# Graph attention with residual and layer norm: x added by an accumulating DMA from GpSimd in place of a load and a VectorE pass

### What does this kernel compute?

```python
x, adj = normal((32, 512, 1024)), adjacency((32, 512, 512))      # float32, int32 0/1
Wh  = matmul(x, W)                                               # W: 1024 x 1024
e   = leaky_relu(Wh1 + Wh2)                                      # one number for each row and head
att = softmax(where(adj == 0, NEG_INF, e), axis=-1) * adj
out = elu(matmul(att, Wh))                                       # heads side by side
return layernorm(x + out, axis=-1)                               # eps 1e-5, no scale, no shift
```

### What does the change do?

`x_tile`, its load on SyncE and the pass `add_x` on VectorE are gone. GpSimd waits for the exponential and issues a DMA that reads 512 KB of x and adds it to the exponential in SBUF. VectorE's residual sum waits for that DMA. The -1 is left out: it shifts a whole row, and the norm subtracts the row's mean.

```diff
--- before.py
+++ after.py
@@ -50,7 +50,6 @@
 
         W_high = sb("W_high", [P, K, D], F32R)
         W_low = sb("W_low", [P, K, D], F32R)
-        x_tile = sb("x_tile", [P, T, D])
         xT_tile = sb("xT_tile", [P, 2, K, P])
         xT_high = sb("xT_high", [P, 2, K, P], F32R)
         xT_low = sb("xT_low", [P, 2, K, P], F32R)
@@ -106,7 +105,7 @@
 
         W_loaded = [sem(f"W_loaded{i}") for i in range(T)]
         a_loaded = sem("a_loaded")
-        x_loaded = [sem(f"x_loaded{t}") for t in range(T)]
+        x_added = [sem(f"x_added{t}") for t in range(T)]
         xT_loaded = [sem(f"xT_loaded{i}") for i in range(2)]
         adjT_loaded = [sem(f"adjT_loaded{t}") for t in range(T)]
         adj_loaded = [sem(f"adj_loaded{t}") for t in range(T)]
@@ -137,7 +136,6 @@
         z_ready = sem("z_ready")
         exp_ready = sem("exp_ready")
         below_ready = sem("below_ready")
-        residual_ready = sem("residual_ready")
         y_ready = sem("y_ready")
         mean_ready = sem("mean_ready")
         sq_ready = sem("sq_ready")
@@ -162,9 +160,6 @@
 
         @block.sync
         def _(sp):
-            def load_x(n, t):
-                sp.dma_start(x_tile[:, t, :], x_rows[n, :, :]).then_inc(x_loaded[t], 16)
-
             def load_xT(n, t):
                 sp.dma_start(xT_tile[:, t % 2, :, :], xT_rows[n, :, :, :]).then_inc(xT_loaded[t % 2], 16)
 
@@ -199,9 +194,6 @@
                     if t < 2 or not last:
                         sp.wait_ge(xT_low_ready, n + 1)
                         load_xT(n + 2, t)
-                    if not first:
-                        sp.wait_ge(residual_ready, n - T + 1)
-                    load_x(n, t)
                     if not last:
                         sp.wait_ge(adjT_low_ready, n + 1)
                         load_adjT(n + T, t)
@@ -401,16 +393,9 @@
                                         xT_high[:, t % 2, :, :].bitcast(F32),
                                         ALU.subtract).then_inc(xT_low_ready, 1)
 
-            def add_x(m, b, t, place=exp_place):
-
-                dve.wait_ge(exp_ready, m + 1)
-                dve.wait_ge(x_loaded[t], 16 * (b + 1))
-                nc.vector.scalar_tensor_tensor(place[t], place[t], -1.0, x_tile[:, t, :],
-                                               ALU.add, ALU.add).then_inc(residual_ready, 1)
-
-            def residual_sum(m, t, place=exp_place):
-
-                dve.wait_ge(residual_ready, m + 1)
+            def residual_sum(m, b, t, place=exp_place):
+
+                dve.wait_ge(x_added[t], 16 * (b + 1))
                 nc.vector.scalar_tensor_tensor(z[:, t, :], z[:, t, :], 0.0, place[t],
                                                ALU.max, ALU.add,
                                                accum_out=row_sum[:, t:t + 1]).then_inc(y_ready, 1)
@@ -515,8 +500,6 @@
             def batch(b, first, last):
                 for t in range(T):
                     n = T * b + t
-                    if not first:
-                        add_x(n - T, b - 1, t)
                     if t < T - 1 or not last:
                         split_x(n + 1, t + 1)
                     count_neighbours(b, n, t, first and t == 0)
@@ -529,7 +512,7 @@
                     if t == T - 1:
                         exponents(b, 0, first)
                     if not first:
-                        residual_sum(n - T, t)
+                        residual_sum(n - T, b - 1, t)
                     if t == T - 1:
                         scales(b, 0, first)
                     split_Wh(n, t, 1, False)
@@ -544,22 +527,17 @@
                 scale_rows(b, 1, 0, first)
                 exponents(b, 1, first)
                 scale_rows(b, 1, 1, first)
-                if last:
-                    add_x(m, b, 0, exp_place_last)
                 scale_rows(b, 2, 0, first)
                 scales(b, 1, first)
                 scale_rows(b, 2, 1, first)
                 if last:
-                    residual_sum(m, 0, exp_place_last)
+                    residual_sum(m, b, 0, exp_place_last)
                 scale_rows(b, 3, 0, first)
-                if last:
-                    add_x(m + 1, b, 1, exp_place_last)
                 scale_rows(b, 3, 1, first)
                 if last:
-                    residual_sum(m + 1, 1, exp_place_last)
+                    residual_sum(m + 1, b, 1, exp_place_last)
                     for t in range(2, T):
-                        add_x(m + t, b, t, exp_place_last)
-                        residual_sum(m + t, t, exp_place_last)
+                        residual_sum(m + t, b, t, exp_place_last)
 
             over_batches(dve, batch)
 
@@ -585,6 +563,10 @@
                 pool.tensor_tensor(bound[:, :, t:t + 1], bound[:, :, t:t + 1], neg_inf[:].unsqueeze(2), ALU.add)\
                     .then_inc(bound_ready, 1)
 
+            def add_x(m, t, place=exp_place):
+                pool.wait_ge(exp_ready, m + 1)
+                nc.gpsimd.dma_start(place[t], x_rows[m, :, :], accum_op=ALU.add).then_inc(x_added[t], 16)
+
             def inverse_std(m, t):
 
                 pool.wait_ge(sq_ready, m + 1)
@@ -603,11 +585,15 @@
             def batch(b, first, last):
                 for t in range(T):
                     n = T * b + t
+                    if not first:
+                        add_x(n - T, t)
                     row_bounds(n, t, first and t == 0)
                     if not first:
                         inverse_std(n - T, t)
 
             over_batches(pool, batch)
+            for t in range(T):
+                add_x(T * (B - 1) + t, t, exp_place_last)
             for t in range(T):
                 inverse_std(T * (B - 1) + t, t)
 
```

### What does the profiler show before the change?

How to read it: one execution, slowest core, us unless ns; L and a number is a source line. 1 busy time by engine, 2 the same in 40 slices (tenths; PEclk the granted TensorE clock), 3 DMA queues, 4 the chain that set the end, 5 groups by cost and what they waited for, 6 DMA issues and landing times.

```text
span 1903.7 us, 28079 instructions
## 1 busy us (share of the span) xinstructions
PE 1875.3 (99%) x8256; PEld 1540.7 (81%) x8256; DVE 1396.4 (73%) x2697; ACT 1005.1 (53%) x1513; POOL 296.6 (16%) x1034
## 2 busy tenths in 40 slices
PE   7999999999999999999999999999999999999996
PEld 6888888888888888888888888888888888888885
DVE  5677767777777777777777777777777767777776
ACT  4346554455544465544555445554446554455546
POOL 0011111111111111111111111111111111111112
PEclk9999999999999999999999999999999999999998
DMA  7344443344433444334444444443344443344422
GB/s 282 94 155 146 154 143 132 132 143 159 145 134 129 155 159 152 133 130 148 143 154 143 132 132 148 164 141 132 132 159 149 154 137 132 139 143 154 143 100 100
DMA packets 93477, 273.99 MB, mean 144 GB/s; under 512 B 10384, under 2 KB 10384, under 8 KB 93328
## 3 DMA queue, kind: packets, MB, share of 16 engines
q1 hardware_dynamic: 93456, 273.72, 42.6%
HBM read 206.57 MB, written 67.11 MB: 144 GB/s over the span
## 4 chain that ended last, share of the span: by engine, by line
PE 98%; DMA 1%; DVE 0%; ACT 0%; POOL 0%; SPq 0%; issue 0%; POOLq 0%; DVEq 0%
PE Wh_ps L229 25%; PE Wh_ps L231 24%; PE Wh_ps L230 24%; PE hp_ps L249 12%; PE hp_ps L247 12%; DMA elu_neg<-in_a 0%; PE wide_ps L281 0%; DVE W_low L493 0%; DMA z<-in_W 0%; POOL rstd L596 0%; POOL var_eps L594 0%; ACT z L316 0%; DVE xT_low L400 0%; DVE a_sum L499 0%; ACT a_sum L322 0%
## 5 line engine op out<-in xcount | busy, mean ns | idle before, releaser
L229 PE MATMUL Wh_ps<-W_high,xT_high 128*128 128x512 f32 x2048 | 802.8, 392 | 11.5 <-DVE xT_low L400 11.5
L230 PE MATMUL Wh_ps<-W_low,xT_high 128*128 128x512 f32 x2048 | 798.5, 390 | 0.0
L231 PE MATMUL Wh_ps<-W_high,xT_low 128*128 128x512 f32 x2048 | 798.4, 390 | 0.0
L229 PEld LDWEIGHTS Wh_ps<-W_high,xT_high 128*128 128x128 f32 x2048 | 385.4, 188 | 92.1 <-issue 8.8
L231 PEld LDWEIGHTS Wh_ps<-W_high,xT_low 128*128 128x128 f32 x2048 | 385.4, 188 | 80.9
L230 PEld LDWEIGHTS Wh_ps<-W_low,xT_high 128*128 128x128 f32 x2048 | 385.6, 188 | 79.1
L424 DVE TENSOR_TENSOR Wh_low<-Wh_ps,Wh_high 128x512 fp32r<-128x512 f32 x256 | 176.4, 689 | 305.7 <-ACT Wh_high L357 303.7
L249 PE MATMUL hp_ps<-Wh_low,adjT 128*128 128x512 f32 x1024 | 398.5, 389 | 0.1
L247 PE MATMUL hp_ps<-Wh_high,adjT 128*128 128x512 f32 x1024 | 398.3, 389 | 0.0
L357 ACT ACTIVATE Wh_high<-Wh_ps 128x512 fp32r<-128x512 f32 x256 | 150.9, 589 | 264.2 <-PE Wh_ps L231 264.2
L485 DVE TENSOR_TENSOR z<-hp_ps,att_scale 128x512 f32<-128x512 f32 x256 | 177.1, 692 | 151.8 <-PE hp_ps L249 147.6
(11 more groups left out here) (63 smaller groups left out, 1187.4 us busy)
## 6 DMA issues: line engine op xcount, KB each, us to landing
xT_tile<-in_xT SPq DMA_DIRECT2D x128, 512.0 KB, 4.8
x_tile<-in_x SPq DMA_DIRECT2D x128, 512.0 KB, 3.3
out<-z SPq DMA_DIRECT2D x128, 512.0 KB, 3.9
adjT_tile<-in_adjT SPq DMA_DIRECT2D x128, 256.0 KB, 2.6
adj_tile<-in_adj SPq DMA_DIRECT2D x128, 256.0 KB, 2.8
z<-in_W SPq DMA_DIRECT2D x8, 512.0 KB, 4.9
elu_neg<-in_a SPq DMA_DIRECT2D x1, 1024.0 KB, 8.8
```

The costliest lines, as they stand in the source:

```text
L229: nc.tensor.matmul(bank[:], high, W_high[:, k, cols], start=(k == 0), stop=False)
L230: nc.tensor.matmul(bank[:], high, W_low[:, k, cols], start=False, stop=False)
L231: return nc.tensor.matmul(bank[:], low, W_high[:, k, cols], start=False, stop=(k == K - 1))
```

### How long did it take before?

| | before |
|---|---|
| time, median of 3 | 1906.01 us (1905.89 to 1909.04) |
| profiled execution | 1905.46 us, its span 1903.7 us |
| TensorE matmul busy | 1875.3 us (99%), granted clock 0.996 |
| VectorE busy | 1396.4 us (73%) |
| ScalarE busy | 1005.1 us (53%) |
| GpSimd busy | 296.6 us (16%) |
| DMA, hardware queue | 273.72 MB, 42.6% of 16 engines |
| chain that ended last | TensorE 98%, DMA 1% |
| matmuls of W (L229, L230, L231) in the chain | 25%, 24%, 24% |
| matmuls of adjacency (L247, L249) in the chain | 12%, 12% |

### What happened to the run time?

Run time went up by 0.74%.

With the change the kernel takes 1921.57 us in the median of four runs (1916.96 to 1923.83), before it took 1906.3 us (1905.89 to 1909.04): the ratio is 1.0074, interval 1.0053 to 1.0095. It is slower by 0.7%. The profiled execution took 1916.96 us, the fastest of the four, with a span of 1915.2 us against 1903.7 us.

The account below looks back on a forecast made before the run. TensorE was taken as the bound, with the chain of waits on it for 98% of the span. 1906 + 43 for the batches + 3 at the end gave 1952 us, range 1905 to 2060; slower by over 0.2% had 0.75.

Parts of the forecast that it names:

- Taking 1.22 us of VectorE out of each tile gives no time back by itself: VectorE's 126 additions of x, 1.22 us each: removing them gives nothing back by itself, since TensorE bounds the kernel.
- The time from the exponential's end to the residual sum (the way) may be about 5.6 us; what is above it is paid in tile 1 and again in tile 2: Tiles 1 and 2: every us above about 5.6 is paid in each and lands at tile 3's small matmul.
- A way of 6.3 us, the likeliest of an estimated 5 to 8: Accumulating DMA of x between exponential and residual sum: estimated 5 to 8 us, likeliest 6.3; a plain 512 KB load takes 3.3.
- the freed pass of VectorE: VectorE's removed addition of x: at most moves up the row count on which the small matmul waits, a few tenths a batch.
- the 1.4 us a batch: Excess latency of tiles 1 and 2, paid at tile 3's small matmul: 2 x (6.3 - 5.6) us, 43 us over some 31 batches.
- 3 us at the end: Last tile: with 6.3 us its residual sum begins 3.4 us later, less some slack in ScalarE: 3 us more.

### Why was the forecast too high?

The forecast was 1952 us; the kernel with the change takes 1921.57 us against 1906.3 (ratio 1.0074, 1.0053 to 1.0095). The direction and the path were right; the added time was forecast three times too large, 46 us against 15. The main cause of the slowdown is the latency of the accumulating DMA, which now stands between the exponential and the residual sum. With the same DMA and the same waits but without the addition the transfer lands in 3.6 us in place of 5.4 and the kernel takes 1905.95 us, as before. With the accumulating DMA going to a tile that nobody reads, and the residual sum waiting for the exponential alone, it takes 1906.93 us: neither the traffic nor GpSimd's requests cost anything measurable, only the wait for the landing does.

1. **Taking 1.22 us of VectorE out of each tile gives no time back by itself: right.** VectorE fell from 1396.4 to 1272.8 us. Where the latency was off the path, the small matmul in tile 3 waited 0.35 us, where before it waited 0.44, and the whole was 1.0004 of before.

2. **The time from the exponential's end to the residual sum (the way) may be about 5.6 us; what is above it is paid in tile 1 and again in tile 2: right.** From one exponential's start to the next it is the way plus 5.22 us: 11.28 us from exponential to exponential with a way of 6.06 us, 12.31 us with a way of 7.09 us. TensorE needs 10.88 us for a tile, so the limit is 10.88 - 5.22 = 5.66 us. With five tiny additions of GpSimd ahead of the DMA the two ways grew by 1.88 us together in one batch, TensorE's wait in tile 3 by 1.89 us, and the kernel took 2009.4 us in one run.

3. **A way of 6.3 us, the likeliest of an estimated 5 to 8: too long.** A typical batch shows 6.06 and 6.16 us: about 0.6 us from the exponential's end to GpSimd's DMA, and 5.4 us to the landing. The two tiles are late by 0.40 + 0.50 = 0.90 us and not by 1.4. Over 31 batches this is 0.5 x 31 = 16 us of the forecast.

4. **What failed most: the freed pass of VectorE was named and then left out of the sum.** The forecast took it for a few tenths a batch and charged all of the lateness to TensorE. But the pass of 1.22 us stood on the very way that had become late, between the exponential of tile 3 and VectorE's row count on which the small matmul waits. Before the change:

```profile
927.88 1.06 ACT L312 ACTIVATE elu_neg<-elu_neg 128x1024 f32<-128x1024 f32 x1
...
932.87 0.15 DVE L526 TENSOR_SCALAR_CACHE_REDUCE wide_row<-adj_sq_sum 128x4 f32<-128x4 f32 x1
```

With the change:

```profile
347.41 1.06 ACT L304 ACTIVATE elu_neg<-elu_neg 128x1024 f32<-128x1024 f32 x1
...
349.45 1.23 DVE L392 TENSOR_TENSOR xT_low<-xT_tile,xT_high 128x1024 fp32r<-128x1024 f32 x1 [0.45 <-ACT xT_high L294]
...
351.80 0.15 DVE L509 TENSOR_SCALAR_CACHE_REDUCE wide_row<-adj_sq_sum 128x4 f32<-128x4 f32 x1
```

Before, the count began 932.87 - 928.94 = 3.93 us after that exponential's end; with the change it begins 351.80 - 348.47 = 3.33 us after it. It is 0.6 and not 1.22 us earlier, since VectorE's next pass now waits for ScalarE's `xT_high`, which ScalarE makes right behind the exponential. So 0.6 us of the lateness are absorbed in each batch: 0.90 us late, yet only 0.74 - 0.44 = 0.30 us more of waiting. All 31 batches follow this: the wait is the lateness less 0.16 us, to 0.01 us, and never under 0.35. With the five additions ahead of the DMA it is 2.78 us late and 2.63 - 0.44 = 2.19 us more. That is 0.6 x 31 = 19 us of the forecast. Without both errors the 1.4 us a batch become 1.4 - 0.5 - 0.6 = 0.3, or 9 us over 31 batches, and the trace shows 9.5.

That the two agree so well is partly luck, for the batches are not alike. The median wait is 0.68 us, 0.24 more than before, which makes some 7 us. Another 2.2 us come from one place: in a late batch GpSimd began the DMA of tile 1 1.97 us after the exponential's end in place of 0.63, and the small matmuls of that batch and the next waited 1.93 and 1.16 us.

```profile
1735.88 0.93 POOL L568 DMA_DIRECT2D elu_neg<-in_x  x1 [4.08 <-issue]
```

The same DMA, the 114th, began late in the four other kernels with a DMA from GpSimd too (3.33 us after the exponential's end in the one without the addition, whose small matmul there waited 2.1 us). The profile shows nothing that GpSimd waited for, and the cause is not known.

5. **3 us at the end: 1.1 us.** The last residual sum began 5.77 us after its exponential's end (1900.87 to 1906.64), against 2.93 us before, 2.8 us later. ScalarE had been behind with squares and normalisations there: before, the last square began 1.7 us after its mean was ready, now 0.04 us after it. That took most of the delay. The last square before:

```profile
1896.59 1.13 ACT L322 ACTIVATE a_sum<-z,minus_mean 128x1024 f32<-128x1024 f32 x1
```

What stays open: the trace is of the fastest run and accounts for 11.5 us, 9.5 of them in the batches, 1.1 at the end and 0.9 at the start, ahead of everything that the change touches. The three other runs are 4 to 7 us longer. A tenth of a us more in each landing would be 2 x 0.1 x 31 = 6 us, by an estimate; no trace of those runs is there to show it. The clock does not show as the difference: the mean granted was 0.995 in all four runs, and between the first 31 us and TensorE's last product the traces before and after both have it at full speed. And the wait of the small matmul is not all: with that matmul 2 us later in TensorE's order its wait was covered in every batch and the kernel took 1912.29 us, 1.0031 of before. In a few batches the adjacency products then waited for late scaled rows, 2.9 us in all; the rest of what remained is not separated.

### What carries over to other kernels?

A transfer that is moved from ahead of its use to between two engines' steps costs its whole latency on that way, and an engine working in program order hands the excess from tile to tile: write down the cycle (the way plus the steps up to the next request) and compare it with the time that the bounding engine takes for a tile. Then subtract what the change takes off that same late way, even where the engine that did it was never the bound. Here the accumulation in the DMA saved a pass of an engine that was not the bound, which gave nothing measurable back; it is free only as long as the way fits, and here it took 6.1 us where 5.66 fitted.

### What did the runs show of the hardware?

- The addition makes the DMA of 512 KB 1.8 us longer (5.4 us from issue to landing against 3.6 for the same DMA of GpSimd without it; 0.3 of the difference is GpSimd's instruction, 0.94 us against 0.63) and doubles the DMA engines' time: 21.3% of 16 engines for 67.12 MB against 10.6%. From the page of the kernel without the addition, the queue of GpSimd's DMAs (packets, MB, share of 16 engines):

```profile
q0 software_dynamic: 18432, 67.12, 10.6%
```

- The landing was steady, 5.1 to 5.6 us over all tiles with the other loads under way. The loads of 256 KB of adjacency got longer beside it, from 2.6 to 3.1 us in the median; the loads of 512 KB for TensorE stayed at 4.8 us.
- A wait of TensorE of 2.6 us cost more than itself: the granted clock was 0.50, its lower level of 1.2 GHz, for some 3 us behind the wait, a loss of 1.7 us. This was not so every time. In the kernel with five additions ahead of the DMA the clock fell behind 16 of the 30 waits of 2.0 to 4.1 us and stayed at full behind the other 14, one of 2.59 us among them; the mean over the run was 0.980. In the changed kernel, with waits of 0.35 to 1.2 us and one of 1.9, it fell behind none of them, and the mean was 0.995.
